# A convolution tile moved from TensorE to VectorE, one bank's order in the opening, and unread products in the last stage

### What does this kernel compute?

```python
q = xt @ Wq.T
logits = (scale * q @ q.T * cmask + (1.0 - cmask) * NEG) * rmask
attn = softmax(logits)
x = x + transpose((attn @ q) @ Wo.T)
# as the kernel computes it, row by row (one row = one position, 512 channels, 8 taps):
y[row, c] = sum over tap of x[row, c - 7 + tap] * w[row, tap]   # the last tap is w + 1, which adds x itself
```

### What was edited?

Tile 0 leaves the TensorE convolution and joins the VectorE steps, eight more, with the schedule of steps and of the diagonal taps shifted; its store moves behind those of tiles 7, 5 and 6. Only unit 1 keeps its shares behind its other products; units 2 and 3 now have them ahead. In the last stage TensorE runs three products that nobody reads ahead of the last output product's wait, and five ahead of the wait for the last convolution.

```diff
-TENSOR_TILES, POOL_TILES = (0, 2, 4), (7,)
-MEANS_AT, WO_AT, TAPS_AT, ATTENDED_AT = (0, 1), (3, 4), 5, {0: 7, 2: 15}
+TENSOR_TILES, POOL_TILES = (2, 4), (7,)
+MEANS_AT, WO_AT, TAPS_AT, ATTENDED_AT = (0, 1), (3, 4), 5, {2: 15}
...
-CONV_STEPS = [(j, tap) for tap in TAP_ORDER for j in (5, 6)] + [(j, tap) for j in (1, 3, 4) for tap in TAP_ORDER]
-CONV_BY = 6 * ((0, 0),) + ((0, 2), (2, 4), (5, 6), (7, 9), (11, 12), (14, 16), (16, 17), (18, 19), (20, 21), (21, 22),
-                           (22, 23), (24, 24), (24, 26), (26, 29))
-CONV_TAIL = 30, 32
-FIRST_COLUMN, MEAN_AT, OPENING_UNITS = 160, 3, (1, 2, 3)
+CONV_STEPS = [(j, tap) for tap in TAP_ORDER for j in (5, 6)] + [(j, tap) for j in (0, 1, 3, 4) for tap in TAP_ORDER]
+CONV_BY = 6 * ((0, 0),) + ((0, 2), (2, 4), (5, 7), (8, 10), (11, 13), (14, 16), (17, 19), (20, 22), (22, 24), (25, 27),
+                           (28, 29), (31, 32), (32, 34), (34, 37))
+CONV_TAIL = 38, 40
+FIRST_COLUMN, MEAN_AT, OPENING_UNITS = 160, 3, (1,)
...
-SPREAD_AT = 5, 10, 14
+SPREAD_AT = 9, 13
...
-STORES = 0, 7, 5, 6, 1, 2, 3, 4
+STORES = 7, 5, 6, 0, 1, 2, 3, 4
...
-                  8: [(("C", 0, 0), (N_BANK,))], 9: [(("C", 0, 1), None)],
                   16: [(("C", 2, 0), (N_BANK,)), (("C", 2, 1), None)]}
...
+    def keep_busy(count):
+
+        for k in order.prior["C", NT - 1]:
+            taken(k)
+        for n in range(count):
+            nc.tensor.matmul(m.banks[0][:, :], m.ident_r[:], m.wo_hi[:, 0, :], start=True, stop=True)
+
...
-    output_rows(NT - 1, [2, 3])
+    output_rows(NT - 1, [2])
+    keep_busy(3)
+    output_rows(NT - 1, [3])
+    keep_busy(5)
     convolve_part(NT - 1, 0)
     convolve_part(NT - 1, 1)
...
-            if n == at + (2 if j == 0 else 1):
+            if n == at + 1:
                 copy_convolved(j)
```

### What did one profiled run look like?

One profiled execution on the slowest core, in us unless ns is written; L12 is line 12 of the kernel. 1 busy time (PEld: TensorE's weight loads), 2 busy tenths in 40 slices (PEclk: granted clock), 3 DMA queues, 4 the chain that ended last, 5 costly groups with the idle time before them and its releaser, 6 DMA issues.

```text
span 165.5 us, 3291 instructions; the slowest of 8 cores (162.2 to 165.5 us)
## 1 busy us (share of the span) xinstructions
PE 142.3 (86%) x1214; PEld 109.3 (66%) x1214; DVE 97.5 (59%) x287; ACT 92.5 (56%) x228; POOL 42.3 (26%) x47
## 2 busy tenths in 40 slices
PE   0893879989997999999899999999999989696650
PEld 0452869968946778777677777777778768473540
DVE  6974525455204463649896687885864641968640
ACT  3034215979505546895995697796879551421110
POOL 6272000000000291695033302333035704001020
PEclk9999789999999759999999999999999999969785
DMA  2665599730000060000000000000000513000102
GB/s 70 185 187 134 178 246 258 219 120 6 0 0 0 4 186 11 0 0 4 2 0 0 4 0 0 4 0 0 8 0 0 194 63 127 2 4 0 67 8 69
DMA packets 3575, 9.76 MB, mean 59 GB/s; under 512 B 480, under 2 KB 480, under 8 KB 3552
## 3 DMA queue, kind: packets, MB, share of 16 engines
q1 hardware_dynamic: 2272, 5.25, 11.6%
q0 software_dynamic: 1280, 4.23, 8.2%
HBM read 7.38 MB, written 2.10 MB: 57 GB/s over the span
## 4 chain that ended last, share of the span: by engine, by line
PE 65%; DVE 15%; ACT 8%; issue 4%; DMA 3%; POOL 2%; POOLq 0%; DVEq 0%
PE bank L1315 13%; PE pair L1196 11%; PE bank L1328 8%; PE pair L1257 7%; PE bank L1347 5%; PE bank L1220 3%; PE pair L1220 3%; PE bank L1290 3%; DMA xg<-x_rows,token_at 3%; ACT prob_short L1444 3%; PE pair L1347 2%; PE bank L1357 2%; DVE weights_then_rows L1683 2%; PE pair L1252 2%; DVE choice L298 2%
## 5 line engine op out<-in xcount | busy, mean ns | idle before, releaser
L1444 ACT ACTIVATE prob_short<-pair,neg_max_short 128x576 f32<-128x576 f32 x36 | 26.5, 735 | 25.7 <-DVE neg_max_short L1627 22.4
L1627 DVE CUSTOM_DVE_ANT_0 pair<-pair,mask_row_short 128x576 f32<-128x576 f32 x36 | 26.7, 778 | 23.5 <-PE pair L1257 15.4
L1196 PE MATMUL pair<-ident,prob_short 128*128 128x128 f32 (+1 forms) x180 | 27.9, 287 | 0.3 <-ACT prob_short L1444 0.3
L1196 PEld LDWEIGHTS pair<-ident,prob_short 128*128 128x128 f32 (+1 forms) x180 | 19.9, 139 | 6.6 <-issue 4.1
L1683 DVE SCALAR_TENSOR_TENSOR weights_then_rows<-xg,weights_then_rows 128x512 f32<-128x512 f32 (+1 forms) x35 | 23.1, 673 | 0.5
L273 POOL DMA_INDIRECT xg<-x_rows,token_at x8 | 8.2, 1021 | 48.1 <-DVE token_at L306 46.7
L1315 PE MATMUL bank<-turned_short,v_short 128*64 128x128 f32 x256 | 18.4, 288 | 0.5 <-DVE spread_short L1636 0.2
L1257 PE MATMUL pair<-q_parts_short 64*128 64x288 f32 x192 | 17.7, 318 | 1.1 <-DVE q_parts_short L1602 1.1
L1453 ACT ACTIVATE turned_short<-pair 128x512 f32<-128x512 f32 x32 | 17.1, 590 | 0.2 <-PE pair L1196 0.2
L1315 PEld LDWEIGHTS bank<-turned_short,v_short 128*64 128x64 f32 x256 | 14.5, 142 | 3.5 <-issue 2.9
L1257 PEld LDWEIGHTS pair<-q_parts_short 64*128 64x128 f32 x192 | 13.8, 193 | 4.3 <-issue 2.7
(11 more groups left out here) (138 smaller groups left out, 245.5 us busy)
## 6 DMA issues: line engine op xcount, KB each, us to landing
x_by_channel<-x SPq DMA_DIRECT2D x2, 1024.0 KB, 8.4
weights_then_rows<-wqT SPq DMA_DIRECT2D x1, 1024.0 KB
weights_then_rows<-woT SPq DMA_DIRECT2D x1, 1024.0 KB, 14.0
wo_by_row<-wo SPq DMA_DIRECT2D x1, 1024.0 KB, 16.8
xg<-x_rows,token_at POOLq DMA_INDIRECT x8, 4.2
out<-weights_then_rows,token_at POOLq DMA_INDIRECT x8
mask<-maskT SPq DMA_DIRECT2D x1, 4.0 KB, 1.6
```

Source lines behind the costliest of these rows:

```text
L1196: return nc.tensor.matmul(out, rows, m.ident[:], start=True, stop=True, is_transpose=True)
L1444: nc.scalar.activation(r.prob[:, n % 2, hh, :].rearrange("p (a k) -> p a k", a=2), s[:, :, 0:HALF], ACT.Exp, bias=r.neg_max[:, n % 2, hh:h ...
L1627: nc.vector.tensor_tensor_reduce(s, s, r.mask_row[:].rearrange("p (a k) -> p a k", a=2), -SCALE, BIG, ALU.add, ALU.min, r.neg_max[:, n % 2 ...
```

### What were the times without the change?

| what | value |
|---|---|
| time, median of 3 | 168.43 us |
| profiled execution, its own time | 167.28 us |
| profiled execution, span of the slowest core (core 3) | 165.5 us |
| spans of all cores | 162.2 to 165.5 us |
| mean granted TensorE clock by core | 0.937 to 0.968 |
| TensorE products, busy | 142.3 us (86%) |
| VectorE busy | 97.5 us (59%) |
| ScalarE busy | 92.5 us (56%) |
| GpSimd busy | 42.3 us (26%) |

### What was predicted before the run?

It took VectorE to hold TensorE early, TensorE as the chain from about 85 to 125 us, and a lower clock at the end: 168.4 - 2.4 - 1.9 - 0.6 = 163.5, predicted as 163.7 us, range 161.6 to 166.4.

### Faster or slower?

The kernel now needs 2.9% less time.

| what | before | after |
|---|---|---|
| time, median | 168.50 us (4 runs, 168.37 to 168.83) | 163.65 us (4 runs, 163.44 to 164.51) |
| ratio to before | | 0.9705, 95% interval 0.9679 to 0.9732 |
| profiled execution, its own time | 167.28 us | 163.59 us |
| span of the slowest core | 165.5 us (core 3) | 161.9 us (core 1) |
| spans of all cores | 162.2 to 165.5 us | 159.2 to 161.9 us |

The kernel is 4.85 us faster.

A forecast was written before the change was run, and what follows sets the result against it.

The forecast's parts named there:

- three gains of 2.4, 1.9 and 0.6 us: Shares ahead in the opening, 2.4 us; tile 0's convolution moved to VectorE, 1.9 us net; unread products at the end, 0.6 us.
- Opening: Units 2 and 3: attention product and turning of probabilities run during VectorE's reductions; only maxima and normalisation hold; 2.4 us gained.
- both terms: About 85 to 125 us: TensorE's chain loses 4.1 us of tile 0's products; 2.2 us of VectorE's 5.4 us return.
- Last stage: Last convolution: unread products lift the lower clock, saving 1.2 us on TensorE; VectorE's columns allow at most 0.9, 0.6 taken.
- The route to slower: VectorE limits every unit, its 5.4 us stand whole, idle products overrun by 0.8 us: 170.5 us; chance of slower 0.06.
- the early gain: The opening's 2.4 us, which the slower route had lost again from 74 to 85 us, where VectorE already leads.

### Why the time fell by what was forecast, and which steps of the forecast missed

The forecast was 163.7 us with a range of 161.6 to 166.4, as 168.4 less three gains of 2.4, 1.9 and 0.6 us. 163.65 us were measured. With the shares of units 2 and 3 (the spread reciprocals of the softmax sums) put behind the other products again, the changed kernel took 165.81 us; with tile 0's convolution on TensorE again, 165.94 us; without the products that nobody reads, 163.84 us. So the parts are worth 2.2, 2.3 and 0.2 us (the last not told from zero), 4.7 of the 4.85 us; by the ratios to the kernel before they are worth 2.3, 2.3 and -0.1. The main causes are two of like size: tile 0's products no longer stand in TensorE's chain in units 8 and 9, which take 9.0 us in place of 11.5, and the shares ahead of the other work shorten the opening, by 1.2 us on an average core and 2.3 on the slowest. That the total came within 0.05 us of the forecast is luck: by the medians the terms were missed by 0.2, 0.4 and 0.4 us, and these errors cancel in part.

**Opening: the size held, the mechanism only in part.** The forecast let TensorE do an attention product of 2.60 us and the turning of the next probabilities while VectorE reduces the mean row, and counted 2.4 us gained, without a working. The 2.60 us had been read on a core at half clock; at full clock the two products take 1.46 and 1.02 us. TensorE does them under the reductions now, but two maxima (0.66 us each) and the normalisation that the next shares wait for, which used to be hidden under them, now stand alone. From the end of the reductions to those shares there are 1.72 us now (core 7: 58.53 to 60.25) and were 2.74 us before (core 0: 57.61 to 60.35). So a core at full clock gains at most 1.0 us, and only 0.4 on the half of the cores where VectorE's normalisation begins late: from the reductions to unit 5 it takes 7.0 to 7.7 us, before 8.0. This is the step that missed: 2.4 us were forecast for it, and 0.4 to 1.0 were measured.

The rest is the granted clock, as far as the traces go. With the shares behind, three of eight cores ran this stage at half clock for 6.8 us, in the kernel before as in the changed kernel with the order put back (9.5 to 10.9 us from the reductions to unit 5). With them ahead, in the traces of the changed kernel and of three variants of it, eight of 32 cores had half clock there, none for more than 3.4 us (at most 9.4 us from the reductions to unit 5). The worst core thus gains 1.5 us here, and the time is that of the slowest core: over three executions of each the eight spans average 161.58 us with the shares behind and 160.34 with them ahead, the slowest of them 164.13 and 161.87. How the clock makes up the whole of that 2.3 us is not shown, since the other executions have no trace. Products that nobody reads, put into TensorE's wait with the shares behind, brought back nothing that can be told (165.85 us).

On the clock, the Trainium skill says in "TensorE: Matmul & The Clock Gate", section "What's actually happening", that a monitor gates TensorE's clock by how busy the engine has been, and that its window does not restart with the kernel. By that rule, which cores are hit should differ among cores that do the same work, and the traces agree: in one execution of the kernel with the shares behind, core 7 took 10.9 us for the stage and core 6 took 8.0 us.

**Tile 0: both terms mis-sized, and the errors partly cancelled.** The forecast took 4.1 us from TensorE and let 2.2 us of VectorE's steps come back. With the tile's convolution on no engine, the stretch from unit 8 to the last rounding takes 67.5 us; on VectorE 68.1 to 68.3; on TensorE 70.8. So 3.3 of the 4.1 us can be gained, because without the products the loop of maxima, exponentials and scores paces unit 8, and the maxima of unit 10 wait for two other steps of VectorE (from 88.65 to 90.05 us on the slowest core, its scores having begun at 88.53). The eight steps, 5.4 us of VectorE, cost 0.7 us (0.8 by the medians). The net is 2.6 us in this stretch and 2.3 in the kernel's time, where 1.9 were forecast. Of the 0.7 us, 0.2 stand in units 8 and 9 (8.8 us without the steps, 9.0 with them) and the rest later, in units 10 and 17 (58.8 us from unit 10 to the last rounding without the steps, 59.1 to 59.3 with them). Against the kernel before nothing is lost there (59.2 to 59.3 us). TensorE's chain of 5.6 us a unit leaves VectorE room, and the 0.8 us by which unit 16's maximum comes later (10.3 us after unit 14's, 9.5 before) is gone at unit 17 (13.0 in both), behind the convolution of tile 2.

**Last stage: the mechanism was right, the worth of the unread products close to nothing.** In all six traces with them the last convolution ran at full clock on all eight cores, its first half in 1.5 us instead of 2.5 to 2.7. As forecast, VectorE's own columns then end last, and the stage takes 5.1 us, 0.4 to 0.7 us less than on the seven cores that had half clock there before the change. The step that missed is that the clock would still fall without these products: the changed kernel without them fell to half clock on two cores only, not on the slowest, and took 163.84 us, where the forecast had 0.6 us for them. So the 0.4 us by which this stage is shorter on the slowest core is not shown to be their work; no run added them to the kernel before.

**Clock elsewhere.** Near 140 to 148 us five cores before and two after ran at half clock, at about 1 us each, and the slowest core before was one of the five. Nothing in the diff touches that place, and with the shares behind, or with tile 0 on TensorE, no core had it there, while with filled waits in the opening four had; so part of the 3.6 us between the two slowest spans is chance, and the share of the change in it is not known.

The route to slower, VectorE as the limit of every unit, did not occur: VectorE is busy 102.2 of 161.9 us, and its steps cost 0.7 of 5.4 us. Nor was the early gain lost again behind the opening, as that route had it: from unit 5 to unit 8 every core of both kernels took 17.1 us.

### What carries over to other kernels?

When a wait is filled by reordering, the gain is not the length of the work moved into it, but that work less what used to hide beneath it: find the next arrival at the same place before summing. Here 2.5 us of products were moved and 1.0 us gained at full clock. Read the length of that work at the clock it will run at: the same product took 2.60 us on one core and 1.46 on another. Moving work to a second engine costs only where that engine is in the loop; here 5.4 us of it cost 0.7. And where the time is that of the slowest of eight cores, read a stage on all of them: one core's clock dip is neither a cost of every core nor free.

### What did the runs show of the hardware?

The granted TensorE clock had two levels in all traces, 1.0 and 0.5 (2.4 and 1.2 GHz), and a stretch at half clock could follow quite short waits of the engine: in the kernel with the shares behind, the clock fell at 56.5 us on core 3, some 2 us after a wait of 1.03 us.

The same code with the same wait of 1.47 us ahead of it ran at half clock on core 3 and at full clock on core 4 of one execution (2.69 and 1.53 us for eight products). Why the clock fell ahead of the last convolution on seven cores before the change, but on two in the changed kernel without unread products, is not explained by these runs. Before the change plus the unread products alone was not tried.

With the shares ahead, VectorE's normalisation after the two maxima began with an idle time of 0.4 to 0.7 us on four cores and with none on the other four: cores 0 to 3 in the changed kernel and in three of its variants (without the unread products, with tile 0 on TensorE, with it on no engine), cores 4 to 7 in the variant with the wait filled, which ran on another chip than these variants. TensorE's wait for it is then 1.46 to 1.73 us in place of 0.89. By the trace's semaphore events VectorE waits for the signal of the attention product: on core 0 of the changed kernel its last matmul starts at 59.51 us and its signal comes at 61.91, with those of the two next groups of products at 61.97 and 62.03, while on core 5 the signal comes 0.3 us after the last matmul's start (59.16 and 59.46). With the shares behind no signal came so late at this place. Why the signals are late on one half of the chip is open.

The half clock that followed this wait fell on six of the eight cores whose wait was 1.62 to 1.73 us, and on none of the eight with 1.46 to 1.56 us or the fourteen with 0.89 (four traces; on the last two cores the clock had fallen ahead of the place). With the wait filled it followed on none of eight.
